# Transposed outputs and sums by ones in a local attention stage of a fused fp32 kernel

**Profile.** How to read it: one execution, slowest core, us unless ns; L and a number is a source line. 1 busy time by engine, 2 the same in 40 slices (tenths; PEclk the granted TensorE clock), 3 DMA queues, 4 the chain that set the end, 5 groups by cost and what they waited for, 6 DMA issues and landing times. The chain is left out here.

```text
span 8821.8 us, 153462 instructions
## 1 busy us (share of the span) xinstructions
PE 7830.5 (89%) x54122; PEld 5558.5 (63%) x54138; DVE 6446.9 (73%) x12740; ACT 5625.4 (64%) x10035; POOL 1520.0 (17%) x1289
## 2 busy tenths in 40 slices
PE   7888887999997888888889998588888888889998
PEld 6677766666673444444467776466666666666667
DVE  8999998776567999999933333777765666676777
ACT  7888887888346778787834443255553555537886
POOL 0000000000220000000011111244431334310002
PEclk9999998999998999999989999799999999999999
DMA  1000000000000222222210000000000000000000
GB/s 50 0 0 0 0 0 1 0 0 0 0 0 31 80 82 81 82 82 80 74 66 0 0 0 16 0 0 0 0 0 5 0 0 0 0 0 1 0 0 20
DMA packets 54594, 166.00 MB, mean 19 GB/s; under 512 B 7658, under 2 KB 31936, under 8 KB 37696
## 3 DMA queue, kind: packets, MB, share of 16 engines
q1 hardware_dynamic: 54464, 164.27, 5.3%
HBM read 155.84 MB, written 8.42 MB: 19 GB/s over the span
## 5 line engine op out<-in xcount | busy, mean ns | idle before, releaser
L979 ACT ACTIVATE l1f_hT<-l1f_pH,l1f_b 128x512 f32<-128x512 f32 x512 | 351.9, 687 | 563.1 <-PE l1f_pH L892 554.8
L469 DVE TENSOR_TENSOR_SCAN l0a_state<-l0a_decay,l0a_drive 128x1024 f32<-128x1024 f32 x256 | 584.5, 2283 | 39.4 <-ACT l0a_decay L697 39.4
L2702 POOL TENSOR_TENSOR l2t_inv<-l2t_n,minus_half 128x16 f32<-128x16 f32 x128 | 420.0, 3282 | 1032.5 <-DVE l2t_n L2601 1032.2
L1981 PEld LDWEIGHTS l1a_p<-l1a_prod,ident 128*128 128x128 f32 x4096 | 472.3, 193 | 167.1 <-DVE l1a_prod L1856 127.0
L824 DVE SCALAR_TENSOR_TENSOR l1f_r<-l1f_pY,l1f_gates,l1f_r 128x128 f32<-128x128 f32 x512 | 144.1, 344 | 591.1 <-PE l1f_pY L900 591.1
L1981 PE MATMUL l1a_p<-l1a_prod,ident 128*128 128x128 f32 x4096 | 489.8, 278 | 75.4 <-DVE l1a_prod L1856 70.7
L582 PE MATMUL l0a_pY<-l0a_prod,ident 128*128 128x256 f32 x2048 | 537.6, 410 | 0.1
L688 ACT ACTIVATE l0a_dta<-l0a_dt,l0a_a_floor,l0a_a_half 128x255 f32<-128x255 f32 x1024 | 528.1, 589 | 0.8
L900 PEld LDWEIGHTS l1f_pY<-shared,l1f_hT 128*128 128x128 f32 x4096 | 471.3, 192 | 33.5 <-issue 31.6
L900 PE MATMUL l1f_pY<-shared,l1f_hT 128*128 128x128 f32 x4096 | 478.4, 276 | 0.0
L892 PE MATMUL l1f_pH<-l1f_xT,shared 128*128 128x512 f32 x1024 | 463.3, 595 | 0.0
(11 more groups left out here) (497 smaller groups left out, 20398.2 us busy)
## 6 DMA issues: line engine op xcount, KB each, us to landing
l1a_window<-val_rows SPq DMA_DIRECT2D x128, 1024.0 KB, 4.7
val_rows<-l1a_val SPq DMA_DIRECT2D x32, 128.0 KB, 1.9
shared<-L_ffn_W SPq DMA_DIRECT2D x1, 2048.0 KB
out<-rows SPq DMA_DIRECT2D x1, 2048.0 KB, 8.7
out<-rows SPq DMA_DIRECT2D x1, 1280.0 KB, 6.0
l0a_w_conv<-L_attn_conv_w SPq DMA_DIRECT2D x1, 1024.0 KB, 5.0
l0a_pick<-bc_pick SPq DMA_DIRECT2D x1, 1024.0 KB, 6.7
shared<-L_ffn_w SPq DMA_DIRECT2D x1, 1024.0 KB, 6.5
```

Source lines behind the costliest of these rows:

```text
L469: chain.link(eng.tensor_tensor_scan(out=state[k][:, :, :].rearrange("p g s -> p (g s)"), data0=decay[k][:, :, :].rearrange("p g s -> p (g ...
L979: eng.activation(hT[e % 2][:, c, :], pH[k % 4][:, :], ACT.Gelu, bias=b1[:, k:k + 1] if has_bias else 0.0).then_inc(h_ready, 1)
L1981: ins = eng.matmul(p4[:, t * P:(t + 1) * P], core.ident[:, :], prod[k][:, j, :], start=(k == 0 and j == 0), stop=(k == 1 and j == RUN - 1))
L2702: eng.tensor_tensor(inv[t][:, :], n2[t][:, :], core.minus_half[:, 0:2 * H], ALU.pow).then_inc(inv_ready, 1)
```

**Timings so far.**

| what | value |
|---|---|
| median of 3 runs | 8824.16 us (8823.74 to 8831.35) |
| time of the profiled execution | 8823.62 us |
| its span | 8821.8 us |
| TensorE matmul busy | 7830.5 us (89%) |
| TensorE weight load busy | 5558.5 us (63%) |
| VectorE busy | 6446.9 us (73%) |
| ScalarE busy | 5625.4 us (64%) |
| mean granted TensorE clock | 0.958 of full |
| from 6900 to 7700 us, inside the second depth: TensorE, VectorE, ScalarE, GpSimd busy | 706.45, 536.58, 446.28, 319.47 us |
| granted TensorE clock in the same 800 us | 1.00 |

**Reference program.**

```python
# L2_ffn: DIM 128, DEPTH 2, HEADS 8, DIM_HEAD 64, WINDOW 64, INNER 512
qkv = h @ wqkv
q, k, v = jnp.split(qkv, 3, axis=-1)
q, k, v = (to_heads(q), to_heads(k), to_heads(v))
q = l2norm(q) * qs
k = l2norm(k) * ksc
q, k = rotary_xpos(q, k)
# local_attention
sim = jnp.einsum('bhwid,bhwjd->bhwij', bq, bk)
mask = (i < j) | (i > j + WINDOW) | (j == -1)
sim = jnp.where(mask, -jnp.finfo(sim.dtype).max, sim)
attn = jax.nn.softmax(sim, axis=-1)
out = jnp.einsum('bhwij,bhwjd->bhwid', attn, bv)
...
x = x + o @ wo
```

**Modification.** The values have 64 columns now and are the weights; the transposed probabilities move. An even and an odd head go to the two halves of the output's partitions (column tiles), so that `pO` holds the outputs already transposed. The sums of the probabilities come from a second product, in which a 128x64 tile of ones is the weights, into a bank of its own, `pD`, where each sum stands in 64 partitions. VectorE takes the reciprocal of all of `pD`, 128x512 values where there were 128x8, and writes the product straight to `oT`. The transposes of the outputs and ScalarE's copy of them are gone, and a tile's product with `wo` waits for one slot of `pT` less. The second block of keys of tile 1 uses all 128 partitions, its first 64 rows of probabilities being zero from a memset at the start.

```diff
@@ -2471,19 +2471,20 @@
 
 
         qT = [S.sb(f"qT{n}", [P, 4, SEQ]) for n in range(2)]
-        v = [S.sb(f"v{n}", [P, TILES, H, D + 1]) for n in range(2)]
+        v = [S.sb(f"v{n}", [P, TILES, H, D]) for n in range(2)]
+        ones = S.sb("ones", [P, D])
+        rden = S.sb("rden", [P, 4, P])
 
         prob = [S.sb(f"prob{k}", [P, 4, SEQ]) for k in range(2)]
         highest = [S.sb(f"highest{k}", [P, 4]) for k in range(2)]
         probT = [S.sb(f"probT{k}", [P, 2, 4 * P]) for k in range(2)]
-        rden = [S.sb(f"rden{k}", [P, H]) for k in range(2)]
-        o = [S.sb(f"o{k}", [P, L2_INNER]) for k in range(2)]
         oT = [S.sb(f"oT{k}", [P, 4, P]) for k in range(2)]
         y = [S.sb(f"y{k}", [P, P]) for k in range(2)]
         pQ = S.ps("pQ", [P, 2, 512])
         pT = [S.ps(f"pT{k}", [P, 512]) for k in range(2)]
         pS = S.ps("pS", [P, 4, 256])
-        pO = S.ps("pO", [P, 2, 512])
+        pO = S.ps("pO", [P, 4, P])
+        pD = S.ps("pD", [P, 4, P])
...
@@ -2504,7 +2505,7 @@
             return slice(64 * t, P + P * t)
 
 
-        LEFT = [("y", 2), ("o", 3), ("y", 3)]
+        LEFT = [("y", 2), ("y", 3)]
 
         def steps(u, more, left):
 
@@ -2518,12 +2519,10 @@
                     out += [("qk", lane, 0, a) for a in range(2)]
                 if u % HALF_U == 2 and more:
                     out += [("rows", 1 - lane)]
-                if u % 2 == 1 and u >= 3:
-                    out += [("o", (u - 3) // 2)]
                 if u % 2 == 0 and u >= 4:
                     out += [("y", (u - 4) // 2)]
-                if left and u < len(LEFT):
-                    out += [("left",) + LEFT[u]]
+                if left and u in (0, 2):
+                    out += [("left",) + LEFT[u // 2]]
...
@@ -2571,9 +2570,9 @@
             @block.vector
             def _(eng):
                 chain = Chain(eng, S.v_chain)
+                eng.memset(ones[:, :], 1.0)
                 for n in range(2):
-                    eng.memset(v[n][:, :, :, D:D + 1], 1.0)
-
+                    eng.memset(probT[n][0:64, 1, :], 0.0)
                     eng.memset(S.xT[n][64:128, 0:1], 0.0)
                 eng.sem_inc(tables_ready, 1)
 
@@ -2622,11 +2621,8 @@
                     def outputs(k):
 
                         eng.wait_ge(o_in_psum, last * 4 + (k + 1))
-                        o4 = pO[:, :, 0:4 * (D + 1)].rearrange("p b (h d) -> p b h d", h=4)
-                        chain.link(eng.reciprocal(rden[k % 2][:, :].rearrange("p (b h) -> p b h", b=2), o4[:, :, :, D]))
-                        eng.tensor_tensor(o[k % 2][:, :].rearrange("p (b h d) -> p b h d", b=2, h=4), o4[:, :, :, 0:D],
-                                          rden[k % 2][:, :].rearrange("p (b h) -> p b h", b=2).unsqueeze(3)
-                                          .to_broadcast([P, 2, 4, D]), ALU.mult).then_inc(o_ready, 1)
+                        chain.link(eng.reciprocal(rden[:, :, :], pD[:, :, :]))
+                        eng.tensor_tensor(oT[k % 2][:, :, :], pO[:, :, :], rden[:, :, :], ALU.mult).then_inc(o_ready, 1)
 
                     def add_y(k, left):
...
@@ -2795,34 +2791,31 @@
                         eng.wait_ge(fill_copied, fill(i, n, 3 * t + 2)[0] + 1)
                         if u or not isinstance(i, int) or i:
                             eng.wait_ge(o_ready, i * 4 + u // 2)
-                    for b, (kb, lo) in enumerate(blocks(t)):
+                    for b, (kb, _) in enumerate(blocks(t)):
                         eng.wait_ge(passed_copied, first_prob + (b + 1))
-                        for r in range(4):
-                            hh = 2 * (r % 2) + r // 2
-                            ins = eng.matmul(pO[:, g, hh * (D + 1):(hh + 1) * (D + 1)],
-                                             probT[u % 2][lo:P, b, r * P:(r + 1) * P], v[n][lo:P, kb, 4 * g + hh, :],
-                                             start=(b == 0 and r == 0), stop=True,
-                                             skip_group_check=not (b == 0 and r == 0), tile_position=(lo, 0))
+                        begins = g == 0 and b == 0
+                        pT_b = probT[u % 2][:, b, :]
+                        for j in range(2):
+                            for par in range(2):
+                                r = 2 * par + j
+                                eng.matmul(pO[64 * par:64 * par + 64, 2 * g + j, :], v[n][:, kb, 4 * g + 2 * j + par, :],
+                                           pT_b[:, r * P:(r + 1) * P], start=begins and j == 0, stop=True,
+                                           skip_group_check=not (begins and j == 0), tile_position=(0, 64 * par))
+                        for par in range(2):
+                            ins = eng.matmul(pD[64 * par:64 * par + 64, 2 * g:2 * g + 2, :], ones[:, :],
+                                             pT_b[:, 2 * par * P:2 * (par + 1) * P].rearrange("p (j s) -> p j s", j=2),
+                                             start=begins, stop=True, skip_group_check=not begins,
+                                             tile_position=(0, 64 * par))
                     if g == 1:
                         ins.then_inc(o_in_psum, 1)
 
                 def pass_on(i, more, of, what):
 
-                    left = what[0] == "left"
-                    kind, k = what[-2:]
-                    if kind == "o":
-                        eng.wait_ge(o_ready, of * 4 + (k + 1))
-                        out = bank(*passed(i, more, what))
-                        for c in range(4):
-                            ins = eng.transpose(out[:, c * P:(c + 1) * P], o[k % 2][:, c * P:(c + 1) * P],
-                                                core.ident[:, :])
-                    else:
-
-                        at, which = passed(i, more, what)
-                        eng.wait_ge(passed_copied, at)
-                        out = pT[which]
-                        for c in range(4):
-                            ins = eng.matmul(out[:, 0:P], oT[k % 2][:, c, :], wo[:, c, :], start=(c == 0), stop=(c == 3))
+                    _, k = what[-2:]
+                    eng.wait_ge(o_ready, of * 4 + (k + 1))
+                    out = bank(*passed(i, more, what))
+                    for c in range(4):
+                        ins = eng.matmul(out[:, 0:P], oT[k % 2][:, c, :], wo[:, c, :], start=(c == 0), stop=(c == 3))
                     ins.then_inc(passed_in_psum, 1)
 
...
@@ -2901,7 +2894,7 @@
                         eng.activation(sq[t][:, a, :], pQ[:, which, :], ACT.Square).then_inc(fill_copied, 1)
                     at, which = fill(i, lane, vals)
                     eng.wait_ge(fill_in_psum, at + 1)
-                    eng.copy(v[lane][:, t, :, 0:D], pQ[:, which, :].rearrange("p (h d) -> p h d", h=H))\
+                    eng.copy(v[lane][:, t, :, :], pQ[:, which, :].rearrange("p (h d) -> p h d", h=H))\
                        .then_inc(fill_copied, 1)
 
...
@@ -2923,14 +2916,11 @@
                 def copy_passed(i, more, what, of=None):
 
                     at, which = passed(i, more, what)
-                    kind, k = what[-2:]
+                    _, k = what[-2:]
                     eng.wait_ge(passed_in_psum, at + 1)
-                    if kind == "o":
-                        ins = eng.copy(oT[k % 2][:, :, :], pT[which][:, :].rearrange("p (c s) -> p c s", c=4))
-                    else:
-                        if k >= 2:
-                            eng.wait_ge(y_added, (S.turns - 1 if i is None else of) * 4 + (k - 1))
-                        ins = eng.copy(y[k % 2][:, :], pT[which][:, 0:P])
+                    if k >= 2:
+                        eng.wait_ge(y_added, (S.turns - 1 if i is None else of) * 4 + (k - 1))
+                    ins = eng.copy(y[k % 2][:, :], pT[which][:, 0:P])
                     ins.then_inc(passed_copied, 1)
 
                 def turn(i, more, last):
```

More of the change, by code:

```diff
@@ L2870, in turn @@
                                 rows(i + 1, what[1], place(what))
-                            elif what[0] in ("o", "y"):
+                            elif what[0] == "y":
                                 pass_on(i, more, i, what)
```

**Forecast.** The prediction took the handover between TensorE and VectorE, with the wide reciprocal ahead of `weigh`, as the bound. Delays less removed transposes, 3.4 us for each of 64 half turns, add about 217 us: 9042 us, range 8980 to 9150.

**Effect.** The kernel now needs 4.3% more time.

The changed kernel takes 9207.85 us, the median of 4 runs (9203.17 to 9209.54). Its ratio to the kernel before is 1.043 (95% interval 1.0416 to 1.0444): 384 us slower, above the forecast range. The profiled execution has a span of 9204.4 us.

A forecast was written before the change was run, and what follows sets the result against it.

The forecast's parts named there:

- The length of the reciprocal: VectorE's reciprocal of 512 columns takes 3.3 us, 3.1 us more than before, ahead of the next `weigh`.
- Where it lies on the path: TensorE's `weigh` waits for VectorE's `outputs`, with slack of 0.1 us at one place and 1.4 us at the other.
- The removed work: On TensorE four transposes per tile go, 0.66 us, or 1.32 us a half turn; ScalarE's copy lies beside the path.
- The products: TensorE's new products run side by side in pairs of column tiles; a block takes about 1.0 us again.
- The sum without the clock: TensorE's delays less the removed transposes: 2.3 and 1.0 us, together 3.4 us for each of 64 half turns, about 217 us.
- The step that failed: VectorE stays below full, so its order, and not its total, sets the price, about 217 us in all.

**Why the prediction failed: the waits were foreseen, the fall of the clock was left out.**

The main cause of the slowdown is the reciprocal of 512 columns on VectorE. It takes 3.345 us where the one of 8 columns took 0.194, and TensorE's next product waits for it at two places in each half turn (a half turn is the work of one lane; there are 64). With the reciprocal cut to 8 columns and all else of the change kept, the kernel took 8717.87 us, ratio 0.9871 to before; with it whole, 9207.85 us, ratio 1.043. About three fifths of what the kernel loses against before are the waits less what the rest of the change saves, and two fifths come from TensorE's clock, which falls to half behind one of them.

Four names are used below: `parts` is VectorE's preparation of q and k, `outputs` its division (the reciprocal and the multiply), `weigh` TensorE's products of the probabilities with the values, and the scores are its products of q and k. In one run both waits of TensorE were filled with products whose results are thrown away, three of 512 columns in the first and two in the second, on top of the change.

One half turn of each kernel, between four points of its timelines (the start of `parts` on VectorE, the first `weigh` of the first tile, the scores after it, the first `weigh` of the second tile); the other half turns differ from it by 0.2 us at most, but for the first ones of each depth:

| us | before | change | reciprocal of 8 columns | change, TensorE's two waits filled |
|---|---|---|---|---|
| `parts` to first `weigh` | 4.73 | 7.88 | 4.74 | 7.88 |
| to the scores | 4.66 | 6.70 | 4.37 | 4.37 |
| to the second `weigh` | 9.19 | 11.12 | 8.77 | 11.09 |
| to the next `parts` | 9.63 | 8.45 | 8.46 | 8.45 |
| half turn | 28.21 | 34.15 | 26.34 | 31.79 |
| x 64, against before | | +380 | -120 | +229 |
| measured against before in its own set of runs | | +384 | -114 | +242 |

- *The length of the reciprocal.* The prediction drew a line through 128x8 (194 ns) and 128x64 (542 ns) and said 3.3 us. It is 3.345 us, and 1.74 us for 256 columns. This step held. The trace has 6.25 ns for each further column, where the multiply over the same 512 columns takes 0.69 us, 1.35 ns each. The Trainium skill ("VectorE: DVE Perf Modes", section "First, the fixed hardware budget") says that the reciprocal is an iterative divide with a repeat count of 8; that fits the slow operation of the trace, but no run here shows how the engine divides.
- *Where it lies on the path.* The prediction said that `weigh` waits for `outputs` with 0.1 us of slack at one place and 1.4 us at the other. The path held: both waits are there. The sizes held at the first place, where the first row of the table grew by 3.15 us for 3.0 forecast. At the second the reciprocal adds 2.35 us (11.12 against 8.77 with the one of 8 columns) where 1.7 was forecast. In the kernel with 8 columns the division there ends at 7418.51 us and `weigh` begins at 7419.40, so the rest of the change had itself used up about half a microsecond of the slack.
- *The removed work.* The transposes were put at 1.32 us a half turn. With the reciprocal of 8 columns the half turn is 1.87 us shorter than before. The rest comes in the main from two waits that went away: the product with `wo` ahead of the second tile's `weigh` (0.83 us before, none now) and the transposes of the probabilities ahead of the last `weigh` (0.32 us before, none now). The new products save next to nothing.
- *The products.* They were put at about 1.0 us per block as before, and the upper side of the range was kept for a longer one. In the change two blocks at full clock start 0.92 us apart (7401.82 and 7402.74 us in its timeline), against 2.04 us for two blocks before. Eight instructions of 128 columns and four of 256 are 2048 columns, as many as four projection instructions of 512, which take 1.98 us; in 0.92 us they are possible only side by side. The Trainium skill ("TensorE: Matmul & The Clock Gate", section "The mechanism" of its part on packing small matmuls) says that each small tile of the array can hold weights of its own and that the products of such tiles overlap; the trace agrees. The products were not the cause: put into the kernel before, without any of them, a reciprocal of 512 columns cost 656 us, more than in the change, since there the clock fell behind both waits.
- *The sum without the clock.* The waits less the savings were put at 3.4 us a half turn, 217 us. With TensorE's waits filled, so that its clock stayed at 1.00, they came to 3.58 us, and the kernel took 9070.77 us against the 9042 forecast. That these agree so well is in part luck: the waits are 5.45 us (31.79 against 26.34) for 4.7 forecast, the savings 1.87 for 1.32, and the two misses nearly cancel.
- *The step that failed.* "VectorE's order, and not its total, sets the price" took every instruction of TensorE at its old length. But the wait for the reciprocal also changes them, since TensorE stands still for 3.67 us where the longest wait of a half turn was 0.83 us before. Behind it the granted clock is 0.50 (1.2 GHz) for 5.68 us, and the stretch from `weigh` to the scores takes 6.70 us instead of 4.37: 2.33 us a half turn, 149 us in all. That is the term the sum lacked, and it carries the time past the upper bound of 9150. That TensorE has two clocks, 1.2 and 2.4 GHz, and that what it did before decides between them, is also what the Trainium skill says ("TensorE: Matmul & The Clock Gate", section "What's actually happening"); the trace agrees with 0.50 behind the wait and 1.00 from 7426.00 us to the end of the half turn.

That the standing still causes the fall is shown and not only argued: with three products of waste put into the first wait the same stretch took 4.38 us, and with both waits filled the kernel, doing more, was faster than the change by 1.5% (ratios 1.027 and 1.043 to before). What makes the clock fall after one wait and not after another stays open. In the change it fell after 3.67 us and not after 2.28; with half of the reciprocal it fell after 2.07; in the kernel before with the reciprocal added it fell after 3.45 and after 1.72. The length of the one wait does not order these, and with only the first wait filled one and the same wait of 2.29 us at the second place was followed by a fall in one half turn (0.58 on average from 7312.96 to 7317.00 us) and by none in another (1.00 from 7444.96 to 7450.00 us).

**What to carry to other kernels.**

Sums that were spread over the partitions by a product of ones cost TensorE next to nothing here, but the reciprocal was then taken of every copy; count its columns at the reciprocal's own rate (6.25 ns each here), not at that of a multiply. When a change makes TensorE wait in each turn of a loop, the wait may be followed by a stretch at half clock; here waits of 1.72 to 3.67 us were, at some places, and 2.33 us were lost behind the longest. The test is cheap: fill the wait with products that are thrown away, and look at the granted clock and at the length of an instruction that nobody changed.

**What the runs showed of the hardware that was not expected.**

- Waste work on TensorE made the kernel faster: 9070.77 us with five more products of 512 columns in nearly every half turn, against 9207.85 without.
- With only the first wait filled, the fall of the clock moved to the other wait in 35 of 58 half turns (0.51 for 3.42 us after a wait of 2.17 us), at which the change itself had none after 2.17 or 2.28 us. Where a fall comes depends on more than the wait in front of it.
- A reciprocal of 256 columns cost a little over half of what the one of 512 costs against 8 columns, 257 of 490 us, although the first wait was 2.07 instead of 3.67 us: the stretch from `weigh` to the scores was still 5.97 us against 4.37.
- In that run the stretch from the second `weigh` to the next `parts` was 9.00 us instead of 8.46. TensorE waits there 0.47 us for VectorE, which is late by a 128x128 addition that nobody changed: it took 1.19 us instead of 0.28. It began at 7432.87 us, while an addition on GpSimd ran from 7431.54 to 7433.91, and ended at 7434.06. In the change the same addition began at 7435.80 us, after GpSimd's had ended at 7435.21. That the one held up the other is read from these times and not shown by a run.
